# First latent attention on one Trainium2 core: value products two steps at a time, projections in column tiles beside them, maxima in fixed places

## What was changed

The value products of two steps are issued back to back, in every second step, for the two steps before it. The query, key and output projections are each cut into four products of 32 output columns (four column tiles, as the value products use), and are issued directly behind such a pair; the value projection ("v") and the turns move to the same places. The 24 maxima units of the following group are dealt to 24 fixed places: behind the first score product of a step ("first"), behind the second ("second"), and behind the pair and its projections ("behind"). The turns are issued at the end of step 0 (the second half's maxima) and of step 6 (the next group's first half). The list of units is rebuilt in that order, and ScalarE, GpSimd and VectorE follow it. `P` has six buffers where it had four; the two new ones lie over weights that are used only before the attention. The DMA queue places maxima before it fetches the last group's sums. The last group's last two value products follow behind its last step. The number and the shapes of the maxima, scores, value products, exponentials and reductions are the same.

```diff
@@ -561,8 +561,9 @@
     W = S.latent = State()
     W.Wq, W.Wk, W.Wl, W.Wvo = sb("Wq", [D, H, 64]), sb("Wk", [D, 128]), sb("Wl", [D, 16]), sb("Wvo", [128, 3, D])
     W.cos, W.sin, W.one_row, W.mask = sb("cos", [128, T]), sb("sin", [128, T]), sb("one_row", [128, 1]), sb("mask", [128, CH])
-    W.sums, W.WkvbP = sb("sums", [128, 128]), sb("WkvbP", [128, NG, 64])
-    W.WqnT, W.WkvbD, W.Wo = sb("WqnT", [128, NG, D]), sb("WkvbD", [128, NG, D]), sb("Wo", [128, NG, D])
+    W.sums, W.early = sb("sums", [128, 128]), sb("early", [128, 4 * NG * D])
+    W.WqnT, W.WkvbD, W.Wo = [W.early[:, k * NG * D:(k + 1) * NG * D].rearrange("p (g d) -> p g d", g=NG) for k in range(3)]
+    W.WkvbP = W.early[:, 3 * NG * D:3 * NG * D + NG * 64].rearrange("p (g d) -> p g d", g=NG)
     W.loaded = semaphore(nc, ctx, "l_weights_loaded")
     W.count = 12
 
@@ -590,7 +591,7 @@
 
 
     R, M, KT, NGR = 16, 17, T // 128, B * NG
-    NQ, NOB, NB, PR, NFIRST = 3, 4, 3, 4, 6
+    NQ, NOB, NB, PR, NFIRST = 3, 4, 3, 6, 6
     STEPS = [(c, kt, max(c * CH, kt * 128), (c + 1) * CH - max(c * CH, kt * 128)) for c in range(2) for kt in range(4 * c + 4)]
     NI = len(STEPS)
     FIRST = sum(s[0] == 0 for s in STEPS)
...
@@ -599,9 +600,15 @@
     NORM_AT = FIRST
 
 
-    def turn_steps(n):
-
-        return {3 if n == 0 else 2: 2 * n + 1, NI - 3: 2 * n + 2} if n + 1 < NGR else {2: 2 * n + 1}
+    def turns_ahead(n, i):
+
+        return [1] if (n, i) == (0, 3) else []
+
+    def turns_behind(n, i):
+
+        if i == 0 and n:
+            return [2 * n + 1]
+        return [2 * n + 2] if i == 6 and n + 1 < NGR else []
 
 
     def key_units(b):
@@ -614,18 +621,29 @@
         return [("max", n, qt, p, lo, min(CH, (qt + 1) * 128 - lo)) for c in halves for qt in range(c * KT // 2, (c + 1) * KT // 2)
                 for p in range(2) for lo in range(0, (qt + 1) * 128, CH)]
 
-    def phase_units(n):
-        out = max_units(n + 1) if n + 1 < NGR else []
-        extra = (key_units((n + 2) // NG) if n + 2 < NGR and (n + 2) % NG == 0 else []) + (query_units(n + 2) if n + 2 < NGR else [])
-        for k, unit in enumerate(extra):
-            out.insert(min(len(out), 1 + 2 * k), unit)
-        if n % NG == 1 and n >= NG:
-            for c in range(2):
-                out.insert(len(out) - 3 + 2 * c, ("out", n // NG - 1, c))
-        return out
+    def beside_units(n):
+
+        keys = key_units((n + 2) // NG) if n + 2 < NGR and (n + 2) % NG == 0 else []
+        queries = query_units(n + 2) if n + 2 < NGR else []
+        outs = [("out", n // NG - 1, c) for c in range(2)] if n % NG == 1 and n >= NG else []
+        at = {i: [] for i in range(0, NI, 2)}
+        if keys:
+            at[0] = keys[0:2]
+            at[2] = keys[2:]
+        for unit, i in zip(queries, (4, 6, 8, 10) if n == 0 else (2, 6, 6, 8) if keys else (2, 6, 8, 10)):
+            at[i].append(unit)
+        for unit, i in zip(outs, (8, 10)):
+            at[i].append(unit)
+        return at
 
     def cost(unit):
         return {"max": unit[-1], "v": CH, "out": 2 * CH}.get(unit[0], CH) + 64
+
+    def products(n, i):
+
+        if i % 2 or n + i == 0:
+            return []
+        return [(n, i - 2), (n, i - 1)] if i else [(n - 1, NI - 2), (n - 1, NI - 1)]
 
     units = [("q", 0, p, 0) for p in range(2)] + max_units(0, (0,))
     units.insert(0, ("k", 0, 0))
...
@@ -637,10 +655,43 @@
     units += max_units(0, (1,))
     for k, unit in enumerate(query_units(1)):
         units.insert(SCORES_FROM + 1 + 4 * k, unit)
-    phase_from = []
+    late_units = units[SCORES_FROM:]
+    units = units[:SCORES_FROM]
+    plan, phase_from, emitted_by = {}, [], {}
+
+    def give(pool, places):
+
+        left, weight = list(pool), sum(w for _, w in places)
+        for k, (key, _) in enumerate(places):
+            upto = len(pool) * sum(w for _, w in places[:k + 1]) // weight
+            while len(pool) - len(left) < upto:
+                plan[key].append(left.pop(0))
+        assert not left
+
     for n in range(NGR):
-        phase_from.append(len(units))
-        units += phase_units(n)
+        for i in range(NI):
+            for place in ("first", "second", "beside", "behind"):
+                plan[n, i, place] = []
+    give(late_units, [((0, i, place), STEPS[i][3]) for i in range(3) for place in ("first", "second", "behind")])
+    SPACED = {0: (1, 1, 1), 1: (1, 1, 0), 2: (0, 1, 0), 3: (1, 0, 0), 4: (1, 1, 1), 5: (1, 1, 0),
+              6: (1, 1, 1), 7: (1, 1, 0), 8: (1, 1, 1), 9: (0, 1, 0), 10: (0, 1, 1), 11: (0, 1, 0)}
+    for n in range(NGR):
+        beside, places = beside_units(n), []
+        for i in range(NI):
+            if i % 2 == 0:
+                plan[n, i, "beside"] = beside[i]
+            places += [((n, i, place), count) for place, count in zip(("first", "second", "behind"), SPACED[i]) if n or i >= 3]
+        if n + 1 < NGR:
+            give(max_units(n + 1), places)
+    for n in range(NGR):
+        if n:
+            phase_from.append(len(units))
+        for i in range(NI):
+            if n == 0 and i == 3:
+                phase_from.append(len(units))
+            for place in ("first", "second", "beside", "behind"):
+                units += plan[n, i, place]
+            emitted_by[n * NI + i] = len(units)
     phase_from.append(len(units))
     tile_of, reduced_by, turn_of = [], {}, {}
...
@@ -675,9 +713,9 @@
     order = [("turn", 0)]
     for n in range(NGR):
         for i in range(NI):
-            if i in turn_steps(n):
-                order.append(("turn", turn_steps(n)[i]))
+            order += [("turn", h) for h in turns_ahead(n, i)]
             order += [("s", n, i, p) for p in range(2)]
+            order += [("turn", h) for h in turns_behind(n, i)]
     slot = {x: k for k, x in enumerate(order)}
 
     sums0 = nc.dram_tensor("sums0", [NGR, 128, T], F32).ap()
@@ -698,7 +736,7 @@
         Kh = [sb(f"Kh{i}", [128, T], BF16) for i in range(2)]
         Kl = [sb(f"Kl{i}", [128, T], BF16) for i in range(2)]
         V = [sb(f"V{i}", [128, KT, M]) for i in range(B)]
-        P = [sb(f"P{i}", [128, 2, CH]) for i in range(PR)]
+        P = [sb(f"P{i}", [128, 2, CH]) for i in range(PR - 2)] + [W.early[:, k * 2 * CH:(k + 1) * 2 * CH].rearrange("p (a c) -> p a c", a=2) for k in range(2)]
         t1 = [sb(f"t1_{i}", [128, CH]) for i in range(2)]
         t2 = [sb(f"t2_{i}", [128, CH]) for i in range(2)]
         o = [sb(f"o{i}", [128, T]) for i in range(NOB)]
...
             place_maxima(0)
             for n in range(NGR):
+                place_maxima(2 * n + 1)
                 if n:
                     fetch_sums(n - 1)
-                place_maxima(2 * n + 1)
...
@@ -813,17 +850,21 @@
                     c = unit[2]
                     pe.wait_ge(normed, 4 * (x + 1))
                     for g in range(2):
-                        last = pe.matmul(tile(t), Wvo[:, g, :], packed[(2 * x + g) % 3][:, c * CH:(c + 1) * CH],
-                                         start=(g == 0), stop=(g == 1))
+                        for j in range(4):
+                            last = pe.matmul(tile(t)[32 * j:32 * j + 32, :], Wvo[:, g, 32 * j:32 * j + 32], packed[(2 * x + g) % 3][:, c * CH:(c + 1) * CH],
+                                             start=(g == 0), stop=(g == 1))
                     last.then_inc(tile_ready, 1)
                 elif kind == "k":
-                    pe.matmul(tile(t), Wk[:, :], xn[:, batch(x, unit[2])], start=True, stop=True)\
-                      .then_inc(tile_ready, 1)
+                    for j in range(4):
+                        last = pe.matmul(tile(t)[32 * j:32 * j + 32, :], Wk[:, 32 * j:32 * j + 32], xn[:, batch(x, unit[2])], start=True, stop=True)
+                    last.then_inc(tile_ready, 1)
                 else:
                     _, n, p, c = unit
                     h = (n % NG) * HG + 2 * p
-                    pe.matmul(tile(t), Wq[:, h:h + 2, :].rearrange("d h r -> d (h r)"),
-                              xn[:, batch(n // NG, c)], start=True, stop=True).then_inc(tile_ready, 1)
+                    for j in range(4):
+                        last = pe.matmul(tile(t)[32 * j:32 * j + 32, :], Wq[:, h + j // 2, 32 * (j % 2):32 * (j % 2) + 32], xn[:, batch(n // NG, c)],
+                                         start=True, stop=True)
+                    last.then_inc(tile_ready, 1)
 
             def turn(h):
                 x = slot["turn", h]
...
+
+            def emit_next(n, i, place):
+                nonlocal at
+                for _ in plan[n, i, place]:
+                    emit(at)
+                    at += 1
+
             for n in range(NGR):
                 for i in range(NI):
-                    if i in turn_steps(n):
-                        turn(turn_steps(n)[i])
-                    lo, hi = emitted(n, i - 1), emitted(n, i)
+                    for h in turns_ahead(n, i):
+                        turn(h)
                     scores(n, i, 0)
```

(45 more changed lines are left out.)

## The computation

```python
q = (x @ Wq).reshape(b, t, H, D).transpose(0, 2, 1, 3)
ckv = x @ Wkva
kv_latent, k_rope = (ckv[:, :, :R], ckv[:, :, R:])
kv = (kv_latent @ Wkvb).reshape(b, t, H, NOPE).transpose(0, 2, 1, 3)
...
q = jnp.concatenate([q_nope, _rope(q_rope)], axis=-1)
k = jnp.concatenate([kv, _rope(k_rope)], axis=-1)
v = jnp.concatenate([kv, jnp.zeros_like(k_rope)], axis=-1)
att = jnp.einsum('bhqd,bhkd->bhqk', q, k) / jnp.sqrt(jnp.float32(D))
mask = jnp.tril(jnp.ones((t, t), dtype=bool))
att = jnp.where(mask, att, jnp.float32(-jnp.inf))
att = jax.nn.softmax(att, axis=-1)
y = jnp.einsum('bhqk,bhkd->bhqd', att, v)
y = y.transpose(0, 2, 1, 3).reshape(b, t, H * D)
return y @ Wo
```

## The kernel as it stood

| what | value |
|---|---|
| measured time | 2057.99 us (2056.71 to 2058.29) |
| profiled execution, span | 2053.3 us |
| TensorE (PE) busy, whole span | 1796.1 us, 87% |
| VectorE (DVE) busy, whole span | 1482.7 us, 72% |
| ScalarE (ACT) busy, whole span | 1106.1 us, 54% |
| GpSimd (POOL) busy, whole span | 645.5 us, 31% |
| first turned maxima / last turned maxima of this attention | 221.4 us / 970.2 us |

### Its profile

The page is one execution under the profiler, slowest core; times in us unless marked ns, Lnnn a source line. Parts: engine busy times, 40 slices in busy tenths (PEclk is TensorE's granted clock), DMA queues, the critical chain, the costliest instruction groups (busy, mean ns, idle before and its releaser), DMA issues. The chain is left out here.

```text
span 2053.3 us, 32652 instructions
## 1 busy us (share of the span) xinstructions
PE 1796.1 (87%) x12065; PEld 646.5 (31%) x12065; DVE 1482.7 (72%) x3109; ACT 1106.1 (54%) x1385; POOL 645.5 (31%) x776
## 2 busy tenths in 40 slices
PE   6547899999999999999789988888888888889798
PEld 3115333333333333333333341211211211112465
DVE  5875766666666766665354589999999999995643
ACT  4402245454444444445333238888887888887432
POOL 0031544554454454442141402402501320001154
PEclk9768999999999999999989989999999999999898
DMA  4000000000000000000130201221211221211114
GB/s 132 0 0 1 1 12 25 24 30 23 23 23 23 23 23 23 23 23 34 27 115 11 103 1 37 79 80 50 78 64 59 79 74 58 76 59 35 62 31 144
DMA packets 56266, 91.62 MB, mean 45 GB/s; under 512 B 21652, under 2 KB 30164, under 8 KB 55980
## 3 DMA queue, kind: packets, MB, share of 16 engines
q1 hardware_dynamic: 54540, 85.86, 12.1%
q0 software_dynamic: 1280, 2.62, 0.5%
q10 hardware_dynamic: 288, 1.05, 0.2%
HBM read 46.15 MB, written 38.51 MB: 41 GB/s over the span
## 5 line engine op out<-in xcount | busy, mean ns | idle before, releaser
L1760 DVE TENSOR_REDUCE h_m_half<-h_ps_max 128x1 f32<-128x512 f32 x1024 | 635.8, 682 | 32.1 <-PE h_ps_max L1367 29.4
L1616 ACT ACTIVATE h_P<-h_ps_st 128x1024 f32<-128x1024 f32 x512 | 497.8, 1023 | 86.0 <-PE h_ps_st L1383 83.4
L998 ACT ACTIVATE l_P<-l_ps_st 128x1024 f32<-128x1024 f32 (+3 forms) x384 | 306.9, 809 | 288.3 <-PE l_ps_st L846 287.3
L846 PE MATMUL l_ps_st<-l_Q,l_K 64*128 64x512 f32 (+3 forms) x1536 | 327.8, 506 | 2.5 <-DMA l_Q<-l_m_row 2.5
L1087 DVE CUSTOM_DVE_ANT_0 l_masked<-l_ps_t,l_mask 128x384 bf16<-128x384 f32 (+3 forms) x512 | 230.2, 487 | 82.3 <-PE l_ps_t L804 80.8
L1393 PE MATMUL h_ps_o<-h_P,h_V 128*9 128x512 f32 x2048 | 267.7, 595 | 0.7 <-ACT h_P L1616 0.5
L1367 PE MATMUL h_ps_max<-h_K,h_Q 48*128 48x512 bf16 x1024 | 201.0, 389 | 66.9 <-DVE h_m_half L1760 64.8
L1090 DVE TENSOR_REDUCE l_m_half<-l_ps_t 128x1 f32<-128x512 f32 x256 | 164.8, 686 | 95.3 <-PE l_ps_t L804 95.1
L1047 POOL TENSOR_SCALAR_AFFINE_SELECT l_P<-l_P 128x256 f32<-128x256 f32 x256 | 103.3, 409 | 375.5 <-ACT l_P L998 375.0
L1383 PE MATMUL h_ps_st<-h_Q,h_K 51*128 51x512 bf16 x1024 | 167.3, 379 | 14.4 <-ACT h_P L1616 10.3
L1367 PEld LDWEIGHTS h_ps_max<-h_K,h_Q 48*128 48x128 bf16 x1024 | 49.2, 93 | 387.2 <-DVE h_m_half L1760 372.8
(11 more groups left out here) (452 smaller groups left out, 2235.9 us busy)
## 6 DMA issues: line engine op xcount, KB each, us to landing
sums<-l_o SPq DMA_DIRECT2D x15, 512.0 KB, 2.6
sums<-h_o SPq DMA_DIRECT2D x15, 512.0 KB, 2.6
h_K<-k_parts SPq DMA_DIRECT2D x32, 192.0 KB
h_Q<-q_parts SPq DMA_DIRECT2D x32, 192.0 KB
y_rows<-zero SPq DMA_DIRECT2D x8, 512.0 KB, 4.9
c_W<-c_W SPq DMA_DIRECT2D x32, 128.0 KB, 2.1
c_W<-in_W SPq DMA_DIRECT2D x16, 256.0 KB, 4.0
c_back<-y_rows SPq DMA_DIRECT2D x16, 256.0 KB, 5.4
```

Of the source, the lines that this page charges most:

```text
L846: last = pe.matmul(ps_st[x % 2][:, a, 0:w], K[n // NG % 2][rows, kt * 128:(kt + 1) * 128], Q[n % NQ][rows, c, p, q0 - c * CH:q0 - c * CH + ...
L998: act.activation(P[e % PR][:, :, 0:w], ps_st[slot["s", n, i, p] % 2][:, :, 0:w], ACT.Exp, scale=0.125).then_inc(consumed, 1)
L1616: act.activation(P[e % PR][:, :, :], ps_st[x % 2][:, :, :], ACT.Exp, scale=1.0 / 12.0).then_inc(consumed, 1)
L1760: dve.tensor_reduce(m_half[:, half, 2 * p + a, qt:qt + 1], ps_max[:, t % NB, :], AX.X, ALU.max, negate=True)\
```

## Timing with the edit

Faster: a run takes 1.7% less time than it did.

The changed kernel takes 2022.63 us (median of 4 runs, 2019.34 to 2024.04) beside 2057.35 us for the kernel before on the same chip: a ratio of 0.983, with a 95% interval of 0.9818 to 0.9842. That is 34.7 us less, against about 38 us forecast. The profiled execution's span fell from 2053.3 to 2017.6 us. From the first score product of this attention to the start of its last value product it went from 773.6 us (225.2 to 998.8) to 735.6 us (227.2 to 962.7); nothing else moved by more than 2 to 3 us.

A forecast was written before the change was run, and what follows sets the result against it. TensorE was taken as the bound, 96% busy in the first attention. Fewer excursions save 56 us, about a third is taken back, net about 38 us: 2020 us, with 2001 to 2043 to hold 8 times in 10.

The forecast's parts named there:

- 5.3 us a group: First attention: TensorE time left where it changes between row-tiled and other products; 12 or 13 fewer excursions give 3.5 us a group.
- About a third is taken back: Part of the 56 us lost again: pairs wait for GpSimd's masks behind its rotations, and VectorE lacks tiles; net about 38 us.
- the 70% of the forecast: VectorE's busy share in the first attention, near 67% before, was to rise above 70% after the change.
- The column-tiled projection should cost what the full one does.: On TensorE, the cut projection itself costs the same as the full one, since value products already run column-tiled.
- The strongest way to the slower side: GpSimd's rotations hold four pairs by 1 us each and VectorE's bursts hold maxima as long, ending near 2070 us; slower 0.07.
- Its other half: Second part of the slower case: VectorE's bursts hold the maxima as long again as GpSimd's rotations hold the pairs, 1 us each.

## Afterwards

### Why the prediction was right, and where its steps missed

The prediction was 2020 us, 2001 to 2043; the kernel takes 2022.63 us. Not every step that led there held.

**Main cause.** TensorE bounds this attention (96% busy before, 97% after, granted clock 1.00). It loses about 0.11 us at each change between row-tiled products (scores, maxima), column-tiled ones (value products, cut projections) and full ones. A float32 product stands in the trace as two records, and behind such a change the second is 0.10 us late too if it has 128 weight columns. Putting value products in pairs, cutting the projections into the same column tiles and setting them behind the pairs cut the changes from 514 to 238 and took away 50.7 us of such losses in the trace. With the value products put back to one a step, all else kept, the kernel took 2049.41 us, 26.8 us more than the 2022.63 us of the changed one. With full projections put back alone it took 2032.96 us, 10.3 us more. The column tiles alone, in the kernel before, gained 3.9 us.

**The spacing of the maxima is the second half of the cause, and the prediction's sum has no term for it.** With the maxima units dealt by step width instead of one to a place (near the dealing before, but not the same), and pairs and tiles kept, the kernel took 2060.11 us: level with the kernel before, although it has only 239 changes of tiling. Stalls ahead of maxima units rose from 43.9 to 79.1 us in its trace. With VectorE's reductions cut to 128 columns in both kernels, the one with pairs and tiles dealt by step width was 17.9 us faster than the one before, where with full reductions it was 2.3 us slower. So pairs, tiles and spacing are not terms that add: without the spacing, what the pairs save returns as waits. Some 20 us of them are VectorE's by these two runs; the rest was not taken apart.

**"5.3 us a group, at some 18.75 excursions of 0.28 us; twelve or thirteen fewer save 56 us."** An excursion goes from a row-tiled product to other products and back. The mechanism was right and the total near: the traces have 50.7 us. But both factors were off, and they cancel, which is luck. The forecast gave every value product, projection and turn an excursion of its own, while many stand side by side and share one: the trace before has 230 (14.4 a group, not 18.75) and the one after 102 (6.4), so 128 went and not some 200. Each one that went was worth 0.40 us and not 0.28. Measured, an excursion costs 0.10 us on the way in, 0.116 us on the way out of a column-tiled product, and 0.107 us more when scores come next or when a full projection opens it. Those that were left are cheaper, as 77 of them end at maxima and only 24 at scores, where 153 did before.

**"About a third is taken back", by GpSimd's masks behind its rotations and by VectorE.** The size was near (56 us saved and 38 us kept in the forecast, 50.7 us saved and 34.7 us kept as measured), but the first agent was wrong. TensorE's wait for masks between 300 and 840 us fell from 5.5 to 1.0 us. In its place, stalls ahead of scores rose from 2.4 to 15.8 us and those ahead of maxima from 36.2 to 43.9 us, while stalls at the changes fell from 22.5 to 7.8 us. VectorE's share did not rise above the 70% of the forecast either; it was 68.8 and 68.5% in two stretches of 100 us.

**"The column-tiled projection should cost what the full one does."** True only where nothing disturbs them (0.86 us each). Behind a change of tiling the second record of a full projection is 0.106 us late and that of a column-tiled one 0.026 us. Putting full ones back cost 10.3 us, the change at the pair included, and no term of the forecast names this gain.

**The strongest way to the slower side** needed GpSimd to hold the pairs by 1 us each; the mask waits fell instead. Its other half, bursts of VectorE's work, is what a small change in the dealing brings about (2060.11 us), so that danger was real, but the fixed places avoid it.

### What to carry to other kernels

When TensorE is the bound and a trace shows it busy, look at the distances between starts and not at idle time: the loss at a change of tiling lies inside "busy" here. Put products of one tiling next to each other, and cut wide ones to the tiling of their neighbours. Then deal the rest again, one unit that another engine must empty at a place, because a saved stall only counts if the engine that empties the banks keeps pace: here the same pairs and tiles gained 35 us with one dealing and nothing with another.

### What was not expected of the hardware

A float32 product's second record is late when its first record started late, whether a change of tiling or a stall held it. In the kernel before, all of the 153 second records of scores behind a change were about 0.10 us late. In the kernel after, 19 scores stand behind maxima, without a change of tiling, but start 0.13 to 0.30 us late; all 19 have a second record 0.106 to 0.107 us late too. That is some 2 us of the 15.8 us of stalls ahead of scores. TensorE's timeline after shows one (448.46, 0.97 us to the next start), an undisturbed one (459.30, 0.86 us), and one behind maxima of 128 columns, which is 0.06 us late in its second record (451.21, 0.91 us), as 31 of 32 such scores were in the kernel before:

```profile
448.27 0.22 PE L841 MATMUL l_ps_t<-l_Kh,l_Ql 64*128 64x128 bf16 x2
448.46 1.13 PE L887 MATMUL l_ps_st<-l_Q,l_K 64*128 64x512 f32 x4
449.43 0.38 PE L841 MATMUL l_ps_t<-l_Kh,l_Qh 64*128 64x512 bf16 x2
...
451.21 1.08 PE L887 MATMUL l_ps_st<-l_Q,l_K 64*128 64x512 f32 x4
452.12 0.38 PE L841 MATMUL l_ps_t<-l_Kh,l_Qh 64*128 64x512 bf16 x2
...
459.30 1.02 PE L887 MATMUL l_ps_st<-l_Q,l_K 64*128 64x512 f32 x4
460.16 0.38 PE L841 MATMUL l_ps_t<-l_Kh,l_Qh 64*128 64x512 bf16 x2
```

How late the second record is goes with its weights. The medians, worked out from the starts in the kernels before and after and in the runs with full projections put back and with column tiles alone, with the number of cases and the mean time of one weight load of that form:

```
us late in the second record      undisturbed   behind a change   behind a stall   load, us
scores, 128 columns float32       0.003 (187)   0.107 (153)       0.107 (19)       0.187
full projections, 128, float32    0.002 (12)    0.106 (73)        -                0.188
cut projections, 32, float32      0.002 (60)    0.026 (71)        -                0.108
value products, 17, float32       0.002 (39)    0.014 (191)       -                0.095
maxima, 128, bfloat16             0.003 (179)   0.013 (75)        0.013 (97)       0.094
```

The weight loads of the kernel after, 300 to 840 us (busy us, mean ns; L887 scores, L841 maxima, L902 value products, L865 projections):

```profile
L887 PEld LDWEIGHTS l_ps_st<-l_Q,l_K 64*128 64x128 f32 x1134 | 95.4, 187 | 40.7 <-issue 10.1 <-ACT l_P L1047 8.2
...
L841 PEld LDWEIGHTS l_ps_t<-l_Kh,l_Ql 64*128 64x128 bf16 x568 | 27.8, 94 | 20.4
...
L902 PEld LDWEIGHTS l_ps_o<-l_P,l_V 128*17 128x17 f32 x760 | 16.7, 96 | 40.4 <-issue 34.8 <-ACT l_early L1047 3.7 <-ACT l_P L1047 0.6
L865 PEld LDWEIGHTS l_ps_t<-xn,l_Wq 128*32 128x32 f32 x384 | 12.2, 110 | 23.7 <-issue 21.8 <-DVE l_m_half L1138 1.8
```

In each form the second record is late by the time of one load less some 0.08 us. With the projections of the kernel before cut into column tiles, in their old places, the load went from 0.188 to 0.108 us and the lateness from 0.106 to 0.026 us. That points to the load as the reason, but that run changed the tiling with the number of columns, and why a load does not fit under a first record of 0.427 us was not looked into.

The Trainium skill, page "TensorEngine Tiling (Array Packing)", section "Key Properties", states that a change of the tiling mode, not of the tile alone, drains TensorE. The traces agree in what it costs: a value product followed by another, or by a cut projection, takes 0.86 us, and 0.97 to 0.99 us where the mode changes behind it; and a second record is as late behind a change as behind a stall (0.107 us for scores). They also show that it is the neighbour's tiling that counts and not the product's own: a full projection followed by a turn, which is a full product too, was 0.003 us over its undisturbed cost in the kernel before, and a column-tiled projection followed by a turn 0.116 us over it after.
